# A graph attention kernel: score bound from the weights, node rows stored block by block, first sums split, flag rows issued last

### What is the reference?

```python
h = (layernorm(x) @ W).reshape(N, HEADS, HEAD_DIM)      # N = 6250, 4 heads of 64
alpha_s = einsum('nhc,hc->nh', h, att_src)
alpha_d = einsum('nhc,hc->nh', h, att_dst)
e = leaky_relu(alpha_s[src] + alpha_d[dst])             # 200000 edges and one loop per node
m = segment_max(e, dst)
ex = exp(e - m[dst])
alpha = ex / (segment_sum(ex, dst)[dst] + 1e-16)
x = x + segment_sum(h[src] * alpha[:, :, None], dst).reshape(N, 256) + bias
x = x + ffn(layernorm(x))       # 6 experts, the best 2 per node, three layers of 256
```

### What was edited?

- The bound that is added to the source scores and subtracted from the destination scores is computed from `waug` (sum of squares of each head's score column, times 16.05 squared, square root), once, early in the first phase.
- Scores are shifted block by block, and each block's rows are stored during the projections.
- The schedule work of VectorE is done in three parts behind blocks 2, 3 and 4.
- Step lists go out ahead of the last three stores of node rows; the flag rows behind all stores; the small weights behind the flag rows.
- The first sums (`acc` times the loop weight) are made for block 0 ahead of the loop, and for the others one block in each of the steps 1 to 6.

```diff
+            def store_rows(b):
+                sp.wait_ge(shifted_set, b + 1)
+                sp.dma_start(node_rows[b * BN:(b + 1) * BN, :].rearrange("(t p) c -> p t c", p=P),
+                             acc[:, b * BW * ROW:(b + 1) * BW * ROW].rearrange("p (t c) -> p t c", c=ROW)).then_inc(node_rows_out, 16)
+
             for b in range(2, NB):
                 sp.wait_ge(p1_xn, BW * (b - 1))
                 load_x(sp, b, y[b % 2], x_in[b % 2])
-
+                if b >= 3:
+                    store_rows(b - 3)
+
+            sp.wait_ge(sched_set, 1)
+            with nc.allow_non_contiguous_dma(reason="one word per step"):
+                sp.dma_start(step_lists.rearrange("(l p) -> p l", p=P), made).then_inc(windows_out, 16)
+            store_rows(NB - 3)
+            sp.wait_ge(windows_out, 16)
+            sp.dma_start(lists[0:1, :], step_lists.unsqueeze(0)).then_inc(windows_in, 16)
+            store_rows(NB - 2)
+            store_rows(NB - 1)
+            for q in range(CHUNKS):
+                for h in range(HEADS):
+                    sp.dma_start(flag_rows[q * P:(q + 1) * P, :, h, :],
+                                 change[:, q * GE:(q + 1) * GE].rearrange("p (j e) -> p j e", j=TILES)).then_inc(flags_out, 16)
             for k in range(2):
                 sp.dma_start(rw1[:, k * ROUTER_H:(k + 1) * ROUTER_H], r_w1[k * P:(k + 1) * P, :]).then_inc(weights_in, 16)
...
-            sp.wait_ge(shifted_set, 1)
-            for b in range(NB):
-                sp.dma_start(node_rows[b * BN:(b + 1) * BN, :].rearrange("(t p) c -> p t c", p=P),
-                             acc[:, b * BW * ROW:(b + 1) * BW * ROW].rearrange("p (t c) -> p t c", c=ROW)).then_inc(node_rows_out, 16)
-
-            sp.wait_ge(sched_set, 1)
...
@@ ScalarE, first phase
+                        if b == 0:
+                            act.wait_ge(bound_in, 1)
+                            act.activation(least[:, 12:16], least[:, 8:12], ACT.Sqrt, scale=SCORE_BOUND).then_inc(bound_set, 1)
@@ ScalarE, the loop
+                if type(it) is int and k == BW + 1:
+                    act.wait_ge(acc_set, NB - 1)
@@ TensorE
+                    for kk in range(2):
+                        pe.matmul(bank[6][:, 8:8 + HEADS], ones, least[:, kk * HEADS:(kk + 1) * HEADS], start=(kk == 0), stop=(kk == 1))
@@ VectorE
-            dve.wait_ge(p1_acc, NW)
-            dve.wait_ge(p1_ad, NW)
-            dve.tensor_reduce(least[:, 0:HEADS].unsqueeze(2), score_all.rearrange("p t h -> p h t"), AX.X, ALU.min).then_inc(least_turn, 1)
...
+            def shift_scores(b):
+
+                of = slice(b * BW, (b + 1) * BW)
+                bound = least[:, 12:16].unsqueeze(1).to_broadcast([P, BW, HEADS])
+                dve.wait_ge(bound_set, 1)
+                dve.wait_ge(p1_acc, (b + 1) * BW)
+                dve.wait_ge(p1_ad, (b + 1) * BW)
+                link(dve.tensor_tensor(score_all[:, of, :], score_all[:, of, :], bound, ALU.add))
+                dve.tensor_tensor(st_all[:, of, 4:8], st_all[:, of, 4:8], bound, ALU.subtract).then_inc(shifted_set, 1)
+
+            for b in range(1, NB):
+                p1_norm(b)
+                if b >= 2:
+                    shift_scores(b - 2)
+                p1_apply(b)
+                if b == 2:
+                    schedule_first()
+                if b == 3:
+                    schedule_changes()
+                if b == 4:
+                    schedule_ends()
+            shift_scores(NB - 2)
+            shift_scores(NB - 1)
+            dve.wait_ge(shifted_set, NB)
...
-            link(dve.tensor_tensor(parts_all[:, :, 0:HEAD_DIM], parts_all[:, :, 0:HEAD_DIM],
-                                   self_ps.unsqueeze(2).to_broadcast([P, NW * HEADS, HEAD_DIM]), ALU.mult))
+
+            def init_sums(b):
+                rows = slice(b * BW * HEADS, (b + 1) * BW * HEADS)
+                return dve.tensor_tensor(parts_all[:, rows, 0:HEAD_DIM], parts_all[:, rows, 0:HEAD_DIM],
+                                         parts_all[:, rows, HEAD_DIM:HC].to_broadcast([P, BW * HEADS, HEAD_DIM]), ALU.mult)
+
+            link(init_sums(0))
...
+                if type(it) is int and 1 <= k < NB:
+
+                    init_sums(k).then_inc(acc_set, 1)
+                    dve.wait_ge(acc_set, k)
```

More of the change, by code:

```diff
@@ L67 @@
 LONGEST = max(TILES_AT[i + 1] - TILES_AT[i] for i in range(STAGES))
+SCORE_BOUND = 16.05 ** 2
 LAST_STAGE, SPACING = 11, 7
@@ L555, in gnn_moe_program @@
         p1_xt_ps, p1_xt, p1_h, p1_acc, p1_ad = (sem(f"p1_{n}") for n in ("xt_ps", "xt", "h", "acc", "ad"))
-        least_turn, least_ps, least_row = sem("least_turn"), sem("least_ps"), sem("least_row")
+        bound_in, bound_set, acc_set = sem("bound_in"), sem("bound_set"), sem("acc_set")
         shifted_set, self_fall, self_weight = sem("shifted_set"), sem("self_fall"), sem("self_weight")
@@ L1190, in _ @@
                         last.then_inc(idx_ps, 1)
[L1192 to L1195, removed]
             pe.wait_ge(sched_set, 1)
@@ L1467, in _ @@
             p1_apply(0)
+            for kk in range(2):
+                o = kk * (ROW + HEADS)
+                to_score = waug[:, o:o + ROW].rearrange("p (h c) -> p h c", c=HC)[:, :, HEAD_DIM:HC]
+                link(dve.tensor_tensor(least[:, kk * HEADS:(kk + 1) * HEADS].unsqueeze(2), to_score, to_score, ALU.mult))
             dve.wait_ge(consts, 9)
@@ L1478, in _ @@
             dve.wait_ge(cum_ps, 1)
+            dve.tensor_copy(least[:, 8:12], bank[6][:, 8:8 + HEADS]).then_inc(bound_in, 1)
             link(dve.tensor_copy(cum, bank[6][:, 0:CHUNKS]))
@@ L1490, in _, with schedule_first @@
             dve.tensor_copy(src_f[0:rest, full:full + P], src_i[0:rest, full:full + P]).then_inc(src_rows_set, 1)
-            for b in range(1, NB):
-                p1_norm(b)
-                p1_apply(b)
+            def schedule_first():
+                dve.wait_ge(group_rows_in, 16 * CHUNKS)
+                dst_q = dst_i.rearrange("p (q e) -> p q e", e=GE)
+                link(dve.tensor_single_scalar(first_w, dst_q[:, :, 0:1].rearrange("p q o -> p (q o)"), 7, ALU.arith_shift_right))
+                link(dve.tensor_copy(win_f, first_w))
+                link(dve.tensor_tensor(win_f, win_f, step_no, ALU.add))
+                link(dve.tensor_tensor(win_f, win_f, counts[:, :, 1:2].rearrange("p q o -> p (q o)"), ALU.subtract))
+                link(dve.tensor_single_scalar(neg_w, win_f, -float(P), ALU.mult))
+                link(dve.tensor_single_scalar(win_i, win_f, float(NW - 1), ALU.min))
+                link(dve.tensor_scalar(begin_i, cum, -1.0, 4.0, ALU.add, ALU.mult))
+                link(dve.tensor_single_scalar(slot_i, counts[:, :, 0:1].rearrange("p q o -> p (q o)"), -1.0, ALU.add))
+                link(dve.tensor_single_scalar(slot_i, slot_i, SLOTS - 1, ALU.bitwise_and))
+                link(dve.tensor_single_scalar(slot_i, slot_i, float(RAW), ALU.mult))
+                for q in range(CHUNKS):
+                    link(dve.tensor_scalar(rel_q[:, q * GE:(q + 1) * GE], dst_i[:, q * GE:(q + 1) * GE], neg_w[:, q:q + 1], None, ALU.add))
@@ new lines, in schedule_changes, with schedule_ends @@
+            def schedule_changes():
+                rel3 = rel_q.rearrange("p (q e) -> p q e", e=GE)
+                chg3 = change[:, 0:CHUNKS * GE].rearrange("p (q e) -> p q e", e=GE)
+                link(dve.memset(chg3[:, :, 0:1], 0.0))
+                link(dve.tensor_tensor(chg3[:, :, 1:GE], rel3[:, :, 1:GE], rel3[:, :, 0:GE - 1], ALU.not_equal))
+            def schedule_ends():
+                end3 = end_q.rearrange("p (r e) -> p r e", e=P)
+                chr3 = change[:, 0:CHUNKS * GE].rearrange("p (r e) -> p r e", e=P)
+                link(dve.tensor_copy(end3[:, :, 0:P - 1], chr3[:, :, 1:P]))
+                link(dve.memset(end3[:, :, P - 1:P], 1.0))
+                link(dve.tensor_single_scalar(change[:, 0:CHUNKS * GE], change[:, 0:CHUNKS * GE], -BIG, ALU.mult))
+                dve.memset(small[:, 63:64], 0.0).then_inc(sched_set, 1)
@@ L1527, in _ @@
             dve.tensor_tensor(rest[0], rest[1], pr[:, :, 4:8], ALU.subtract).then_inc(self_fall, 1)
[L1530 to L1553, removed]
             dve.wait_ge(self_weight, 1)
```

### What does the profiler show before the change?

One profiled execution on the slowest core, in us unless ns is written; L12 is line 12 of the kernel. 1 busy time (PEld: TensorE's weight loads), 2 busy tenths in 40 slices (PEclk: granted clock), 3 DMA queues, 4 the chain that ended last, 5 costly groups with the idle time before them and its releaser, 6 DMA issues. The chain is left out here.

```text
span 2589.3 us, 63698 instructions
## 1 busy us (share of the span) xinstructions
PE 2062.9 (80%) x16848; PEld 1580.7 (61%) x16849; DVE 1712.9 (66%) x5628; ACT 1040.7 (40%) x3235; POOL 1781.6 (69%) x1823
## 2 busy tenths in 40 slices
PE   5547777777777888888888888888888886988994
PEld 4435555555555665666566666666666675777873
DVE  5556556566666666767777777777888887775331
ACT  3532233333333333333343344344555553554442
POOL 1067777777777777777777777777777566676754
PEclk9768888788888988998999999999999997999997
DMA  5574444344433444444444444444444346555653
GB/s 162 163 200 108 110 109 108 108 109 109 109 108 108 109 109 108 109 109 109 109 108 109 109 109 109 109 109 109 110 117 115 86 116 203 115 128 111 121 88 52
DMA packets 163840, 298.00 MB, mean 115 GB/s; under 512 B 40896, under 2 KB 102558, under 8 KB 163680
## 3 DMA queue, kind: packets, MB, share of 16 engines
q0 software_dynamic: 96384, 238.69, 36.7%
q1 hardware_dynamic: 53760, 52.01, 6.8%
q10 hardware_dynamic: 13568, 5.85, 0.8%
HBM read 250.47 MB, written 47.53 MB: 115 GB/s over the span
## 5 line engine op out<-in xcount | busy, mean ns | idle before, releaser
L808 POOL DMA_INDIRECT arena<-node_rows,column_data x1568 | 1484.9, 947 | 540.4 <-issue 474.0
L1260 PE MATMUL bank<-arena 128*128 128x260 f32 x3904 | 1061.0, 419 | 2.3 <-DVE arena L1831 2.2
L1260 PEld LDWEIGHTS bank<-arena 128*128 128x128 f32 x3904 | 785.6, 210 | 207.1 <-DVE arena L1831 88.7
L1831 DVE SCALAR_TENSOR_TENSOR arena<-bank,arena 128x512 f32<-128x512 f32 x976 | 664.0, 682 | 1.4 <-issue 1.4
L1798 DVE TENSOR_TENSOR_SCAN scan_ring<-flag_ring,bank 32x128 f32<-32x128 f32 x244 | 99.1, 406 | 444.3 <-PE bank L1311 440.3
L1043 ACT ACTIVATE arena<-bank 128x1024 bf16<-128x1024 bf16 x244 | 249.9, 1024 | 219.3 <-PE bank L1285 219.3
L1786 DVE TENSOR_TENSOR arena<-bank,col_ring 128x512 f32<-128x512 f32 x488 | 325.6, 667 | 16.2 <-ACT col_ring L931 16.2
L1036 ACT ACTIVATE acc<-acc,keep x976 | 260.5, 338 | 175.1 <-DVE acc L1872 102.0
L944 ACT ACTIVATE score_ring<-arena 128x32 f32 x244 | 63.0, 258 | 572.8 <-SPq L666 464.4
L1285 PE MATMUL bank<-ident_b,arena 128*128 128x128 bf16 x1952 | 210.9, 237 | 82.5 <-DVE arena L1786 78.9
L841 POOL DMA_INDIRECT out_dram<-arena x108 | 176.3, 1633 | 136.5 <-DMA out_dram<-arena 61.9
(11 more groups left out here) (280 smaller groups left out, 2123.4 us busy)
## 6 DMA issues: line engine op xcount, KB each, us to landing
arena<-node_rows,column_data POOLq DMA_INDIRECT x1568
arena<-slot_rows SPq DMA_DIRECT2D x54, 260.0 KB, 3.0
node_rows<-acc SPq DMA_DIRECT2D x7, 910.0 KB, 10.2
arena<-in_x SPq DMA_DIRECT2D x7, 768.0 KB, 4.8
out_dram<-acc SPq DMA_DIRECT2D x7, 768.0 KB
ew<-in_L_ffn_expert_w SPq DMA_DIRECT2D x18, 256.0 KB
flag_rows<-ew SPq DMA_DIRECT2D x8, 512.0 KB, 8.1
flag_ring<-flag_rows ACTq DMA_DIRECT2D x244, 16.0 KB
```

The costliest lines, as they stand in the source:

```text
L808: pool.indirect_dma_start(raw(g % SLOTS)[:, j * ROW:(j + 1) * ROW], None, node_rows, bass.IndirectOffsetOnAxis(ap=idx_tab[:, g * TILES + j ...
L1260: last = pe.matmul(bank[6 + v % 2][:, 0:ROW], onehot32(v)[:, j * P:(j + 1) * P], weighted(v)[:, j * ROW:(j + 1) * ROW], start=(j == 0), st ...
L1831: dve.scalar_tensor_tensor(parts[:, q, 0:HEAD_DIM], weight[:, q, :].to_broadcast([P, 2 * HEADS, HEAD_DIM]), CAP, rows[:, q, 0:HEAD_DIM], A ...
```

### How fast was the old version?

| what | value |
|---|---|
| median of 3 runs | 2585.33 us (2579.84 to 2590.06) |
| profiled execution | 2591.1 us |
| its span | 2589.3 us |
| TensorE, VectorE, ScalarE, GpSimd busy | 80%, 66%, 40%, 69% |
| the node row gathers (line 808) | 1568, 947 ns each |
| idle time of VectorE before line 1437, per block, until TensorE released it | 3.41 us |
| mean granted TensorE clock, 80 to 120 and 120 to 160 us | 0.78, 0.50 |

### Faster or slower?

Run time went down by 0.66%.

The changed kernel took 2570.12 us (median of 5 runs, 2567.76 to 2570.64), the kernel before, beside it, 2589.02 us (2579.84 to 2590.24). The ratio is 0.9934, 95% interval 0.9921 to 0.9948: faster by 0.66%, 17 us of 2585. In a second set of five rounds it took 2568.96 us against 2584.33, ratio 0.9934 (0.9922 to 0.9947). Of all executions told of here one, of the kernel with the split undone, fell into a slow state (3175.84 us at a granted clock of 0.555, where the others had about 0.9) and is left out of its median and ratio.

What follows compares the result with a forecast made beforehand. The prediction took GpSimd's issue of gathers to bound the kernel. 19 us from an earlier first gather plus 2 us from the first refill made about 21 us, giving 2565 us, range 2555 to 2576.

Steps and rivals of the forecast that it cites:

- GpSimd sets the pace, so the first gather sets the end: Gather stretch: 1568 gathers of 0.95 us each set the pace, so moving the first moves the end by nearly as much.
- First gather at about 105 us, from 99.46 + 0.5 + 1 + 4.3: After the projections end at 99.46 us: 0.5 for the shift, 1 for issue, 4.3 for the last store to land.
- First step at 128 to 132, and 2 to 5 us of the waits for a slot saved: First refill of the slots: loop's first step at 128 to 132 us instead of 152.90, slot free at 144 to 148.
- The wait that was to shrink: GpSimd's 5.33 us wait, to 168.99 us, after 32 gathers fill the slots; 2 to 5 us of it were to go.
- the sum: Total gain forecast: 19 us from the earlier first gather plus 2 us from the first refill, about 21 us, kept to the end.
- The split sums cost 1.9 us of VectorE in steps that have slack, and nothing else: Early loop steps: the split first sums add 1.9 us to each of six steps, which then have slack.
- the whole second term: First refill of the slots: 2 to 5 us less GpSimd waiting, counted as 2 us in the total.
- The schedule work falls into VectorE's gaps in the projections: Projections: about 9 us of VectorE schedule work fits the gaps where VectorE waited for TensorE.
- The other side: First step no earlier than 152.90 us behind late flag rows and small weights; GpSimd stalls about 24 us, kernel takes 2592 us.
- the 19: Start of the gathers: the first one at about 105 us instead of 123.93, 19 us earlier.

### Why the prediction held, and which of its steps did not

The main cause: the first gather of node rows starts 18.5 us earlier (105.44 against 123.93 us), because only one store of 910 KB, not seven, stands behind the end of the projections, and GpSimd, which issues gathers without a pause from then on, keeps that lead to its last one (2105.9 against 2124.0). With all seven stores issued together again and everything else of the change kept, the first gather came at 123.53 us and the kernel took 2589.22 us against 2585.35 of the kernel before.

- **GpSimd sets the pace, so the first gather sets the end.** Right. In five executions (the kernel before, the changed one twice, the changed one with all stores together, and with the flag rows ahead of the last store) the first gather started at 105.4, 107.0, 116.9, 123.5 and 123.9 us, and the last one 2000.0 to 2001.6 us later. The three executions whose first sums read their weights from PSUM behind an early first gather needed 1994.0 to 1996.8.
- **First gather at about 105 us, from 99.46 + 0.5 + 1 + 4.3.** Right: 105.44; the last store was issued at 100.1 and GpSimd waited 5.70 us. The order of issue mattered as much as the split: with the flag rows issued ahead of that last store the first gather came at 116.90 and the kernel took 2581.28 us.
- **First step at 128 to 132, and 2 to 5 us of the waits for a slot saved.** Mis-sized, and for a reason that the forecast did not have. The first step came at 123.53: it was taken to start behind the flag rows, but in the kernel before the last wait ahead of it was for the step lists, read back from DRAM at 147.13, and after the change for ScalarE's column copies, which ended at 122.1 with the flag rows already landed. With all stores put back together the flag rows went out as late as before, and the step still started 13 us earlier. The wait that was to shrink, 5.33 us, went whole: SyncE freed the first slot at 139.7, before the four slots were full. But the sum leaves out a second wait, which took its place: SyncE then issues 14 DMAs of expert weights and `x` in a row and passes on no slot meanwhile. That wait was 1.81 us before; with the first sums reading their weights from PSUM it was 6.07 and 4.86, and with the split undone 4.37. So without stalled gathers the early waits went from 7.1 us to between 4.4 and 6.1, a gain of 1 to 3 us. In the changed kernel they went to 1.70, because stalled gathers stood in for them.
- **The split sums cost 1.9 us of VectorE in steps that have slack, and nothing else.** This step failed. VectorE did take 2.02 us for each. But the split made the sums read their weights from SBUF instead of PSUM, and each of the seven then held up the gather that GpSimd began beside it until 0.8 us after its own end: seven gathers of 1.7 to 2.75 us, 9.8 us in all, and 10.7 us more busy time of the gathers over the loop. It swallowed the whole second term: the early waits fell by 5.4 us, the gathers took 9.8 us longer. That the time from first to last gather came out even all the same, 2000.1 and 2000.5 us, is owed to late waits for slots, behind 1860 us, of 29.9 us instead of 35.0. No term had them; in a second execution of the changed kernel they were 33.3, and what sets them is not shown. With the weights read from PSUM and the split kept, the gathers beside the sums took 0.95 us and the kernel 2563.5 us twice over, 5.5 us less than the changed kernel beside it; with the whole sum of 13.22 us ahead of the loop, weights in PSUM, it took 2566.34 us. The kernel before already showed the stall: a VectorE addition of 1.22 us with both inputs in SBUF, beside a gather of 1.98 us. The Trainium skill, page "SBUF — State Buffer", section "Who interferes with whom", says that a VectorE instruction with two SBUF inputs contends with a GpSimd instruction that reads SBUF, and that one with at most one SBUF input, outside the two-port performance modes, does not contend with GpSimd. The traces agree: 2.33 us against 0.95 for the gather, which reads its row numbers from SBUF, beside equally long sums.
- **The schedule work falls into VectorE's gaps in the projections.** Right: of its 3.41 us of idle time per block nothing was left behind the first part of the work, 1.09 and 0.74 behind the other two, and it was back at 3.42 in the next block. The projections ended at the same time (VectorE's last wait for them ended at 99.59 us, 99.46 before).

```profile
54.60 2.38 DVE L1447 BATCH_NORM_STATS2 stats<-arena 128x6 f32<-128x256 f32 x7
...
63.85 2.39 DVE L1447 BATCH_NORM_STATS2 stats<-arena 128x6 f32<-128x256 f32 x7 [1.09 <-PE bank L1170]
...
73.08 2.38 DVE L1447 BATCH_NORM_STATS2 stats<-arena 128x6 f32<-128x256 f32 x7 [0.74 <-PE bank L1170]
...
82.30 2.38 DVE L1447 BATCH_NORM_STATS2 stats<-arena 128x6 f32<-128x256 f32 x7 [3.42 <-PE bank L1170]
```

(VectorE in the timeline of the changed kernel; in brackets the idle time before the row, where there was any.)

- **The other side: flag rows and small weights land so late that the first step starts no earlier than 152.90, and nothing is gained.** It did not come: the flag rows had landed by 122.16 us.

So of the sum of 21 us the 19 came (18.5 at the first gather), and the 2 us of the second term did not: 1 to 3 us were there to be had, and the stalls took more. The ratio gives 17 us, the two medians 18.9, the last gather 18.1. That the time lay so near the forecast is in part luck: the second term was small, and the late waits, which nobody had forecast, made up for what the stalls had cost in the profiled execution.

### What carries over to other kernels?

Where one engine issues without a pause from its first instruction to its last, look for what releases the first one: here the last of a row of stores, and one DMA queue's order of issue decided over 11 us of it. When work is moved to run beside GpSimd's indirect DMAs, look at where its operands lie as well as at its length: the same multiplication held the gathers up with both inputs in SBUF and not with one in PSUM. A stall costs only what is not paid out of a later wait: of 8 to 10 us of longer gathers (two executions) some 4 to 5.5 came through. And when a stage starts earlier, ask what its engines do next: here the engine that passes on free slots was soon busy issuing other DMAs. A list that makes a round trip through DRAM behind 4 MB of stores can be the last wait of a stage, though it is small.

### What did the hardware show that was not expected?

- A VectorE multiplication of 2.02 us with both inputs in SBUF stretches a gather that GpSimd begins beside it from 0.95 to as much as 2.75 us; the gather ends 0.8 us after the multiplication. A gather begun 0.75 us ahead of the multiplication (138.49 and 139.24 us) is not stretched. With one input in PSUM a multiplication of 13.22 us stretches none.
- While SyncE issued fourteen DMAs of 128 to 768 KB in a row (expert weights and a block of `x`, 150.75 to 162.25 us), it relayed no free slot, and GpSimd went on 1.1 us after the end of the issue (163.38; in the kernel before 180.50 after 179.36, with the weights in PSUM 162.43 after 161.29). Both kernels have it, but in the changed one it comes where the first stalls are, and it hid 4.4 us of them.
